# 16-head attention with a relative bias: every fourth unit takes its exponentials head by head on ScalarE

## The edit

In layer "G", the second unit of every even group (k = 1, 5, 9, ..., eight of the 32) takes another way. VectorE stores the negated maximum; GpSimd's subtraction is left out for it; ScalarE waits for VectorE's maximum and takes eight exponentials of 77 columns, one for each head, with the negated maximum as bias and the row sum accumulated into `sum`; VectorE leaves out its row sum and takes only the reciprocal. The count that ScalarE waits for on the other units (`below_ready`) is adjusted.

```diff
--- before.py
+++ after.py
@@ -258,6 +258,9 @@
         Y_REG = ps[:, 5, 0:D]
         PT_REG = ps[:, PT_BANK:PT_BANK + 2, :].rearrange("p k n -> p (k n)")
         NG16 = HT * B
+
+        headwise = lambda L, k: L == "G" and k % NU == 1
+        below_count = lambda k: sum(1 for j in range(k + 1) if not headwise("G", j))
 
         def flat_weights(L, k):
             return A["p"][:, k % 2, 0:HPC * SK[L]]
@@ -516,8 +519,14 @@
                     nc.scalar.activation(p[:, :, 0:SC], sub, ACT.Exp).then_inc(s("em_ready"), 1)
                     act.wait_ge(s("em_ready"), 2 * k + 1)
                     nc.scalar.activation(p[:, :, SC], A["em"][:, k % NU, :], ACT.Copy, scale=0.0, bias=1.0).then_inc(s("p_ready"), 1)
+                elif headwise(L, k):
+                    act.wait_ge(s("sub_ready"), k + 1 + done(L, "sub_ready"))
+                    for h in range(HPC):
+                        a = nc.scalar.activation(p[:, h, :], sub[:, h, :], ACT.Exp, bias=A["mx"][:, k % 2, h:h + 1],
+                                                 accum_out=A["sum"][:, k % 2, h:h + 1])
+                    a.then_inc(s("p_ready"), 1)
                 else:
-                    act.wait_ge(s("below_ready"), k + 1)
+                    act.wait_ge(s("below_ready"), below_count(k))
                     nc.scalar.activation(p, sub, ACT.Exp).then_inc(s("p_ready"), 1)
 
             def take_pT(k):
@@ -619,13 +628,13 @@
                     share(2 * (g - 1))
                 if L == "A" and g >= QUANT_AT:
                     ffn_quant_pool(pool, 2 * (g - QUANT_AT))
-                if L == "G" and g < NG16:
+                if L == "G" and g < NG16 and not headwise(L, 2 * g):
                     below_max(2 * g)
                 if g:
                     share(2 * (g - 1) + 1)
                 if L == "A" and g >= QUANT_AT:
                     ffn_quant_pool(pool, 2 * (g - QUANT_AT) + 1)
-                if L == "G" and g < NG16:
+                if L == "G" and g < NG16 and not headwise(L, 2 * g + 1):
                     below_max(2 * g + 1)
                 if g < NG16:
                     add_bias(g)
@@ -704,7 +713,7 @@
                         dve.wait_ge(s("bias_free"), HT + n + 1)
                     else:
                         link(ins_)
-                    ve.tensor_reduce(heads, quad(A["sub"][:, k % 2, :]), AX.X, ALU.max).then_inc(s("sub_ready"), 1)
+                    ve.tensor_reduce(heads, quad(A["sub"][:, k % 2, :]), AX.X, ALU.max, negate=headwise(L, k)).then_inc(s("sub_ready"), 1)
                     return
                 link(ve.tensor_reduce(heads, src, AX.X, ALU.max))
                 ve.tensor_tensor(quad(A["sub"][:, k % 2, :]), src,
@@ -713,7 +722,8 @@
 
             def weigh_sum(k):
                 dve.wait_ge(s("p_ready"), k + 1 + done(L, "p_ready"))
-                link(ve.tensor_reduce(A["sum"][:, k % 2, :], weights_of(L, k), AX.X, ALU.add))
+                if not headwise(L, k):
+                    link(ve.tensor_reduce(A["sum"][:, k % 2, :], weights_of(L, k), AX.X, ALU.add))
                 ve.reciprocal(A["rs"][:, k % 2, :], A["sum"][:, k % 2, :]).then_inc(s("rs_ready"), 1)
 
             def update(g):
```

## The program it belongs to

```python
x = x + jnp.tanh(g_xattn[3]) * _L3_xattn_ref(_layernorm(x, axis=-1), ctx_1024, ctx_1024, mask_BxS2_bk0,
                                             fside_1x16xSxS2_0, ...)
def _L3_xattn_ref(query, key, value, key_padding_mask, bias, q_w, q_b, k_w, k_b, v_w, v_b, o_w, o_b):
    import jax, jax.numpy as jnp
    import numpy as np
    B, S, H, NH = (2, 512, 256, 16)
    HD = H // NH

    def _shape(x):
        b, s, _ = x.shape
        return x.reshape(b, s, NH, HD).transpose(0, 2, 1, 3)
    scale = HD ** (-0.5)
    q = _shape(query @ q_w.T + q_b)
    k = _shape(key @ k_w.T + k_b)
    v = _shape(value @ v_w.T + v_b)
    attn = jnp.einsum('bhqd,bhkd->bhqk', q, k) * scale + bias
    mask = key_padding_mask[:, None, None, :]
    attn = jnp.where(mask, -jnp.inf, attn)
    probs = jax.nn.softmax(attn, axis=-1)
    probs = jnp.where(mask, 0.0, probs)
    denom = jnp.maximum(probs.sum(axis=-1, keepdims=True), 1e-06)
    probs = probs / denom
    ctx = jnp.einsum('bhqk,bhkd->bhqd', probs, v)
    ctx = ctx.transpose(0, 2, 1, 3).reshape(query.shape[0], query.shape[1], H)
    return ctx @ o_w.T + o_b
```

## The kernel as it stood

| what | us |
|---|---|
| time, median of 3 runs (1224.3 to 1233.96) | 1226.91 |
| the profiled execution: its own time | 1229.33 |
| the profiled execution: span in the trace | 1227.4 |
| first to last start of the 32 exponentials of "G" (L521) | 865.9 to 954.6 |
| POOL in the window 866 to 956 us: L613, L607, L602 | 37.8 + 37.7 + 11.7 |
| DVE in that window: L716, L707, L700, L641, L717, L643 | 25.1 + 24.7 + 22.5 + 6.6 + 6.3 + 6.0 |
| ACT in that window: L521, L525, L545, L496, L502, L507, L540, L2778 | 23.0 + 20.8 + 8.0 + 6.6 + 6.5 + 3.5 + 1.2 + 0.6 |

### Its profile

The page is one execution under the profiler, slowest core; times in us unless marked ns, Lnnn a source line. Parts: engine busy times, 40 slices in busy tenths (PEclk is TensorE's granted clock), DMA queues, the critical chain, the costliest instruction groups (busy, mean ns, idle before and its releaser), DMA issues.

```text
span 1227.4 us, 20133 instructions
## 1 busy us (share of the span) xinstructions
PE 1021.6 (83%) x7349; PEld 772.3 (63%) x7349; DVE 764.5 (62%) x2085; ACT 521.2 (42%) x1277; POOL 454.2 (37%) x436
## 2 busy tenths in 40 slices
PE   4888699987898999998999899999998659998400
PEld 3666488877446754775666788887666538886200
DVE  5999522437858877963736665446899546553433
ACT  3576334334337744762616312332666643342100
POOL 0489734300064401561000010000799235556376
PEclk9899899988699999999998999999999859999655
DMA  9400254500010000000000550000221125557343
GB/s 319 186 1 2 66 141 134 154 1 1 1 51 19 2 1 18 2 27 27 1 1 1 140 194 1 1 1 1 84 101 67 47 71 151 162 162 156 94 138 113
DMA packets 59447, 87.02 MB, mean 71 GB/s; under 512 B 21315, under 2 KB 50749, under 8 KB 56541
## 3 DMA queue, kind: packets, MB, share of 16 engines
q1 hardware_dynamic: 51917, 65.48, 16.7%
q0 software_dynamic: 7440, 20.33, 6.3%
HBM read 59.03 MB, written 26.76 MB: 70 GB/s over the span
## 4 chain that ended last, share of the span: by engine, by line
PE 53%; DVE 17%; issue 16%; POOL 8%; ACT 4%; DMA 1%; SPq 0%; POOLq 0%; DVEq 0%
PE ps L2827 6%; PE ps L1498 5%; PE ps L894 5%; PE ps L2230 5%; PE ps L907 5%; POOL pack_F L3083 3%; PE ps L2841 3%; DVE work L716 2%; PE ps L2241 2%; PE ps L2819 2%; PE ps L2308 2%; PE ps L2260 1%; PE ps L408 1%; POOL work L613 1%; PE ps L2274 1%
## 5 line engine op out<-in xcount | busy, mean ns | idle before, releaser
L3075 POOL DMA_INDIRECT dpack<-hall_rows,tile_idx x79 | 74.9, 949 | 90.3 <-DVE tile_idx L2984 39.1
L2173 POOL TENSOR_TENSOR work<-work 128x512 f32<-128x512 f32 x64 | 65.3, 1042 | 115.0 <-DVE work L1975 115.0
L613 POOL TENSOR_TENSOR work<-work 128x624 f32<-128x624 f32 (+1 forms) x64 | 78.4, 1225 | 38.8 <-DVE work L717 37.8
L2827 PE MATMUL ps<-big,work 128*128 x316 | 85.2, 394 | 5.1 <-issue 3.4
L2988 DVE TENSOR_TENSOR work<-work,ps 128x128 f32<-128x128 f32 x79 | 22.9, 290 | 84.0 <-issue 43.0
L3083 POOL DMA_INDIRECT pack_F<-expert_rows,back_idx x64 | 61.7, 963 | 36.2 <-issue 18.9
L2117 ACT ACTIVATE work<-ps,work 128x256 f32<-128x256 f32 x128 | 59.0, 476 | 26.0 <-DVE work L1970 26.0
L525 ACT COPY work<-ps 128x640 f32<-128x640 f32 x64 | 44.3, 693 | 46.7 <-PE ps L408 46.2
L1498 PE MATMUL ps<-work,pack_F 128*128 128x256 f32 x288 | 63.4, 379 | 0.7 <-ACT work L1560 0.7
L2827 PEld LDWEIGHTS ps<-big,work 128*128 128x128 f32 x316 | 56.0, 197 | 10.9 <-issue 5.9
L304 POOL TENSOR_TENSOR hall<-hall,mask_add 128x1232 f32<-128x1232 f32 x16 | 41.3, 2602 | 54.9 <-DMA hall<-in_fside 54.8
(11 more groups left out here) (537 smaller groups left out, 2695.5 us busy)
## 6 DMA issues: line engine op xcount, KB each, us to landing
expert_rows<-work SPq DMA_DIRECT2D x39, 256.0 KB
masked_bias<-hall SPq DMA_DIRECT2D x8, 1232.0 KB, 5.2
dpack<-masked_bias SPq DMA_DIRECT2D x8, 1232.0 KB, 5.3
hall<-in_fside SPq DMA_DIRECT2D x8, 616.0 KB, 7.4
dpack<-in_pack_D SPq DMA_DIRECT2D x1, 4115.0 KB, 16.5
big<-in_w SPq DMA_DIRECT2D x4, 1024.0 KB, 11.7
big<-in_pack_B SPq DMA_DIRECT2D x1, 2052.0 KB, 10.6
pack_F<-in_pack_F SPq DMA_DIRECT2D x1, 2052.0 KB, 23.5
```

The lines of the kernel that those rows point to most:

```text
L613: gp.tensor_tensor(p, p, A["rs"][:, k % 2, :].rearrange("p (h o) -> p h o", o=1).to_broadcast([P, HPC, SK[L]]), ALU.mult).then_inc(s("pn_r ...
L2173: nc.gpsimd.tensor_tensor(LW["p"][:, u, heads, :], LW["p"][:, u, heads, :], LW["rs"][:, u, heads].rearrange("p (h o) -> p h o", o=1).to_br ...
L2827: mm = nc.tensor.matmul(ps[:, GU_B[j % 2], 0:2 * INTER], MW["xT"][:, j % 2, c * P:(c + 1) * P], big[:, bass.ds(at + c * 2 * INTER, 2 * INT ...
L3075: gp.indirect_dma_start(out=fetched(j), out_offset=None, in_=hall_rows[:, :], in_offset=bass.IndirectOffsetOnAxis(ap=tile_idx[:, j:j + 1], ...
```

## Timing with the edit

Change in run time: +1.5%.

The kernel with the change takes 1246.65 us (median of 10 runs, 1241.52 to 1250.45) against 1226.92 us before: a ratio of 1.0154, 95% interval 1.013 to 1.0177, so 19.7 us slower. The profiled execution spans 1246.8 us against 1227.4.

The account below looks back on a forecast made before the run. The prediction took GpSimd to set the pace before, at 11.6 us per four units, and ScalarE's long unit to delay the rest after: about 12.5 us, +0.9, over eight stretches +7 us, 1234 us; range 1225 to 1243 us.

Parts of the forecast that it names:

- GpSimd sets the pace before: Second 16-head attention, before the change: GpSimd limits the pace, with 11.2 of 11.6 us per four units filled.
- what GpSimd and VectorE save is not collected: Per four units, 1.22 us less on GpSimd and 0.81 us less on VectorE bring no gain, as ScalarE delays the rest.
- The long unit costs 3.5 us on ScalarE: Eight exponentials of 331 ns, each with a 206 ns accumulator read, make 4.3 us, taken as 3.5 us for overlap.
- ScalarE's durations then sum to 12.6 us per four units, so the period becomes about 12.5 us: In the attention, ScalarE's durations rise from 9.1 to 12.6 us per four units; about 12.5 us expected per four units.
- The difference of 0.9 us that was forecast: Forecast increase per four units in the attention, from 11.6 to about 12.5 us; over eight stretches, +7 us.
- The delay goes through the copies behind the long unit and through VectorE's wait at the reciprocal: ScalarE's fixed order delays the copies and exponential behind the long unit; VectorE waits at the reciprocal for its last sum.
- Slower by over 1% if nothing overlaps, with a period of 13.4 us and 1241 us: Strongest slower case: long unit 4.3 us, period 13.4 us, time 1241 us; slower by over 1% had chance 0.30.
- No term for TensorE's clock: The prediction named no effect of TensorE's clock anywhere in the kernel and gave it no size.

## Looking back

### Why the prediction missed: a sum of durations in place of a loop of waits

The main cause of the 19.7 us is that ScalarE's head-by-head unit, 2.74 us in place of 0.62, stands in a loop of waits that closes once every four units (the period): the period went from 11.60 to 13.35 us, eight times, an estimated 14.0 us. This is shown by kernels with other lengths of the unit: with 1.27, 2.01 (made in two different ways) and 2.74 us the period was 11.87, 12.60 and 13.35 us, each time the unit plus 10.6. GpSimd's subtraction, which the change takes away, does not matter: with or without it for these units, a unit of 2.01 us gave 12.60 us. VectorE's row sum was never varied by itself. The 10.6 us are not the same steps in all of these kernels. Where VectorE's row sum was left out (units of 1.27 and 2.74 us), the chain goes through the copies behind the unit on ScalarE and through TensorE; where VectorE kept it (both units of 2.01 us), it goes through VectorE's own list. The two ways happen to be equally long, within 0.02 us.

Point by point:

- *GpSimd sets the pace before.* This did not hold. It was busy 11.2 of 11.6 us, and three of its instructions stood in the chain of each period, but relieved of one subtraction of 1.22 us per four units (and VectorE of one row sum), with ScalarE's unit kept short, the kernel took 1226.75 us against 1228.35, within the uncertainty, and the period fell by 0.1 us. A second loop of waits, of 11.5 us through all four engines, came next. That "what GpSimd and VectorE save is not collected" was right, even more than was said: there was nothing to collect.
- *The long unit costs 3.5 us on ScalarE.* Too much: 2.74. The parts were near (an exponential 348 ns against an estimated 331, a read 190 against 206), but both the exponential and the read overlap the next instruction by 0.10 us, and the sum allowed for one such overlap per head.
- *ScalarE's durations then sum to 12.6 us per four units, so the period becomes about 12.5 us.* This is the step that failed. The sum of an engine's durations was taken for the period. The sum was also too high by its own terms: the exponential of 0.72 us that the long unit replaces stayed in it. With that taken out, and with the measured unit, it is 9.1 - 0.72 + 2.74, about 11.1 us, less than the old period, so that this rule would have forecast no loss at all. ScalarE was never full (it still waited 16.9 us ahead of one kind of copy); the period is the time around the loop, 10.6 us of steps on three engines plus the unit. The difference of 0.9 us that was forecast is 1.75 us, and eight times that is 14 us, not 7. That the forecast period came as near as 12.5 was luck: the too long unit and the exponential left in raised a sum that should not have been the period, and the loop's 10.6 us with a unit of 3.5 us would have given an estimated 14.1.
- *The delay goes through the copies behind the long unit and through VectorE's wait at the reciprocal.* This held: in the change TensorE waits 1.69 us for a copy that stands behind the unit in ScalarE's order, and this is the way that the chain takes; VectorE waits 1.78 us at the reciprocal beside it.
- *Slower by over 1% if nothing overlaps, with a period of 13.4 us and 1241 us.* That period came, though everything overlapped, and so for another reason; the time was higher still, 1246.65 us.
- *No term for TensorE's clock.* The sum put it at nothing. In the profiled execution the matmuls right behind the attention (the gate of the eighth layer) took 14.9 instead of 10.0 us, with the granted clock falling from 1.00 to 0.50 (2.4 to 1.2 GHz) in the middle, and dips near both ends of the attention cost more. With filler matmuls in TensorE's new gaps the clock stayed at 1.00 through the attention; the stretch from the block of matmuls ahead of it to the gate was 3.3 us shorter than in the change, still 12.9 longer than before, and the period the same, 13.35 us. In the change itself the clock was 1.00 in all windows from 880 to 950 us, with that period. So the clock is the smaller part: by these traces about 8 us (3.3 and 4.9), with 1.7 us gained elsewhere in the program. By the mean granted clock of whole runs it is less: at 0.920 the change took 1245.9 and 1246.1 us, and at 0.920 and 0.921 the kernel before took 1228.2 to 1230.4, so 15.5 to 17.9 us remain at a like clock, from five runs. Why the clock fell within the gate was not settled: it did so in the change, with the filler, and with eight exponentials without bias or reads (a unit of 1.27 us), and not in the kernel before, with a single exponential and the savings kept, or with a unit of 2.01 us.

### What to carry to other kernels

In a pipeline in which every engine works in order on a ring of short steps, an engine at 97% busy (here GpSimd, 11.2 of 11.6 us) need not be the limit, and taking work from it may bring nothing: follow the chain of waits once around and ask what stands in it. In this kernel time added to an in-order engine counted once per turn, less the slack that its loop had to the longest one: the break-even was a unit of about 0.9 us (11.5 less 10.6, an estimate), and one exponential split into eight, without bias or reads, already passed it with 1.27 us. Before work is split by head to fold in a bias and a sum, add up the fixed price of each piece.

### What the runs showed of the hardware

The price list of splitting one exponential of 616 columns by head on ScalarE: 0.62 us in one instruction, 1.27 us in eight bare ones, 2.01 us with either a bias per partition or an accumulator read, 2.74 us with both. A bias operand raised a 77-column exponential from 257 to 348 ns, and a read of the accumulator is an instruction of its own of 190 ns, of which 0.09 us shows in the spacing, since both it and the exponential overlap their successor by 0.10 us. So eight biases cost as much as eight reads, about 0.73 us.

The Trainium skill's page "ScalarE: Activation LUTs", section "What ACT_TABLE_LOAD costs", gives 186 ns plus 0.833 ns per column with immediate scale and bias, about 93 ns more for each per-partition pointer operand, and an overlap of about 93 ns back to back. For 77 columns that makes an estimated 250 ns without and 343 ns with a bias operand; the traces agree, with 257 and 348 ns, and an overlap of 0.10 us.
